# Third step: GpSimd's second rotation and residual sum behind the scatters; the step with two weight splits is the fifth instead of the eighth

## Chip, cores and metric

The kernel runs on one core of one Trainium2 chip. The metric is the device time of one execution in microseconds (us). The engines are TensorE (PE; PEld is its weight load), VectorE (DVE), ScalarE (ACT), GpSimd (POOL) and SyncE (SP), which only issues transfers. Each runs its own instructions in the order of the program and waits on semaphores.

## The reference

One layer of a network in fp32, on 16 sequences of 256 tokens with 256 features:

```python
q, k, v, g = x @ w_q + b_q, x @ w_k + b_k, x @ w_v + b_v, x @ w_g + b_g      # 8 heads of 32
q, k = theta_shift(q, sin, cos), theta_shift(k, sin, cos)                    # rotation by position
sim = einsum('bhnd,bhsd->bhns', q, k / sqrt(32)) * decay_mask                # causal, gamma ** distance
ret = einsum('bhns,bhsd->bhnd', sim, v)
ret = group_norm_per_head(ret) * gn_weight + gn_bias
x = layernorm(x + (silu(g) * ret) @ w_o + b_o)
# feed-forward, 8 experts, each token to one of them, and a shared one
xr = x * sigmoid(top router logit)            # for the chosen expert only
routed = (up(xr) * silu(gate(xr))) @ down_proj[expert]
shared = (silu(x @ shared_gate_w) * (x @ shared_up_w)) @ shared_down_w
out = layernorm(x + shared + routed)
```

## The kernel before

The first phase works on pairs of sequences, 512 tokens, in a software pipeline of ten steps, t = 0 to 9. Step t does for pair t the projections and the rotation, for pair a = t - 1 the attention, group norm and output product, for pair f = t - 2 the first layer norm, the shared feed-forward and the routing. "Third step", or step 3, is t = 2, step n being t = n - 1 throughout: step 5 is t = 4, step 8 is t = 7, step 9 is t = 8. The second phase, from about 361 us, works through 39 slots of 128 routed tokens.

Products are made from a high part, rounded to the short float of TensorE, and a low part, the rest: three products per pair of operands. So each operand is split: ScalarE writes the high part (`x_hi`, `x1_hi`, `h_high`, `y_top`, `down_top`), and VectorE or GpSimd subtracts it (`x_lo`, `x1_lo`, `h_low`, `y_rest`; `down_rest` on GpSimd). VectorE's low parts of `x`, `h` and `y` read two tensors in SBUF, that of `x1` reads one in PSUM and one in SBUF.

The rotation of q and k: VectorE multiplies the projection by two tables (`products`), shuffles one product within heads (`swap(t, g)`, g being the half of the heads), and GpSimd adds the two (`turn(t, g)`, writes `turned`, L977). The similarities of pair t in step t + 1 read `turned`, the first two groups the half g = 0, the last two g = 1. `residual(a)` (GpSimd, L1020) adds the output bias to the pair's input `x_res`; VectorE's `output_sum(a)` adds the output product to it. `group_rstd(a)` (GpSimd, L1009 and L1014) takes `var` to the power -1/2 in two instructions. `take_seats(f)` is `seat_scores` and four indirect transfers (L1077) that write the seats of the pair's tokens to DRAM; they need VectorE's `find_seats`.

The down weights of the eight experts are split once, in the pipeline: SP loads `dn_raw(e)` (L608), ScalarE makes `dn_top`, GpSimd `dn_low` (L1053), SP stores both (L614, L615). There is one buffer of each, so each load waits for the split before it. `PARTED` says which experts' splits stand in which step. A step with one split has it at its end. A step with two has one in the middle and one at its end: ScalarE's `down_top` stands behind `first_norm(f)`, ahead of the second `ret_copy`; GpSimd's `down_rest` stands ahead of `turn(t, 0)`; SP stores and loads again after `x_res` and `x1`, and in t = 7 also after five loads of 1 MB of the experts' gate and up weights. Before the change t = 7 has two.

The order on TensorE in an ordinary step: for each of four groups similarities of pair a, values of the group before and a part of the projection of pair t; then v, the transposes of the attention's result (L1907) and of `x1` (L1925), the gate projection (L1893), the shared gate and up products (`gate_up_shared`, L1731) with the rank product, the transposes of `y` (L2003), the shared down product (L2021) and the output product. t = 2 has no similarities, since those of pair 1 were made in t = 1. t = 8 has no projection.

In t = 2 VectorE's order is `products(2, 0..3)`, `swap(2, 0)`, `swap(2, 1)`, `x1_lo(0)`, `variance(1)`, `x_lo(3)`, then the products of the shared gate and up with `choose`, `group_norm(1)`, `find_seats` and the `h_low`s among them, `gated(1)`, `y_rest(1)`, `shared_sum(0)`, `output_sum(1)`. GpSimd's is `norm_scales(0)`, the low part of the shared down weights, `turn(2, 0)`, `group_rstd(1)`, `turn(2, 1)`, `residual(1)`, `take_seats(0)`, `down_rest(1)`.

Of the kernel before, what the change touches and what calls it, by code (L numbers as in the profile page):

```python
# [35 lines left out]
PAIRS = SEQS // 2  # L36
# [13 lines left out]
RESTS = 3  # L50
LAST = SLOTS - 1
HALF_FF = FF // 2
PARTED = {1: (0,), 2: (1,), 3: (2,), 4: (3,), 5: (4,), 6: (5,), 7: (6, 7)}
SEATS = (EXPERTS - 1) * TOKENS + SLOTS * P
SEAT = 3
EPS = 1e-5
# [6 lines left out]
def build(nc, x, w_q, b_q, w_k, b_k, w_v, b_v, w_g, b_g, w_o, b_o, gn_w, gn_b, router_w,  # L63
          gate_up, down, sh_gate, sh_up, sh_down, x_t, b_qk, w_o_t, b_o_col, rotation, squares, token_seats, free_seats, out):
    ctx = ExitStack()
    with ctx:
# [370 lines left out]
        def has(i):  # L437

            return 0 <= i < PAIRS
# [66 lines left out]
        def _(sp):  # L506
# [47 lines left out]
            def step(t):  # L554
                if t and has(t + 1):

                    sp.wait_ge(sig.xT_lo, KT * (t + 1))
                    sp.dma_start(x_in[:, :, :], x_t[t + 1].rearrange("p (k n) -> p k n", k=KT)).then_inc(sig.xin, 16)
                if t - 1 in PARTED and t < PAIRS:
                    down_parts_out(PARTED[t - 1][-1])  # L560
# [401 lines left out]
        def _(pool):  # L962
# [10 lines left out]
            def turn(t, g):  # L973

                pool.wait_ge(sig.swap_ok, 2 * t + g + 1)
                pool.wait_ge(sig.prod_ok, 4 * t + 2 * g + 2)
                nc.gpsimd.tensor_tensor(turned[:, g, :, :], turned[:, g, :, :], swapped[:, g, :, :], ALU.add)\  # L977
                    .then_inc(sig.turned_ok, 1)
# [101 lines left out]
            def take_seats(p):  # L1080
                seat_scores(p)
                for q in range(TILES):
                    seat_scatter(p, q)
# [3 lines left out]
            for t in range(PAIRS + 2):  # L1087
                a, f = t - 1, t - 2
                if has(f) and t <= PAIRS:
                    norm_scales(f)  # L1090
                if t == 6:
                    expert_rest(EXPERTS - 2, 1)
                if t in PARTED and len(PARTED[t]) > 1:
                    down_rest(PARTED[t][0])
                if t == 2:
                    shared_down_rest()
                if has(t):
                    if t == 1:
                        early_x_lo(t + 1)
                    turn(t, 0)  # L1100
                    if t == 0:
                        early_x_lo(t + 1)
                    if t == 2:
                        group_rstd(a)
                    if t > 2:
                        residual(a)
                    turn(t, 1)
                    if t == 0:
                        rest_of_shared_gu()
                if has(a):  # L1110
                    if t != 2:
                        group_rstd(a)
                    if t < 3 or t == PAIRS:
                        residual(a)
                if has(f) and t <= PAIRS:
                    take_seats(f)
                if t in PARTED:
                    down_rest(PARTED[t][-1])
                if t == PAIRS:
                    norm_scales(a)  # L1120
# [62 lines left out]
        def _(dve):  # L1183
            def x_lo(t):
                for k in range(KT):
                    dve.wait_ge(sig.xT_hi, KT * t + k + 1)
                    nc.vector.tensor_tensor(xT_of(t)[:, 1, k, :], x_in[:, k, :], f32(xT_of(t)[:, 0, k, :]), ALU.subtract)\
                        .then_inc(sig.xT_lo, 1)
# [18 lines left out]
            def swap(t, g):  # L1207
                dve.wait_ge(sig.prod_ok, 4 * t + 2 * g + 2)

                dve.wait_ge(sig.turned_ok, at(2 * (t - 1) + g + 1))  # L1210
                nc.vector.stream_shuffle(swapped[:, g, :, :], cross[:, g, :, :],  # L1211
                                         [(i + HALF) % HD for i in range(HD)]).then_inc(sig.swap_ok, 1)
# [57 lines left out]
            def y_rest(a):  # L1270

                for k in range(KT):
                    dve.wait_ge(sig.yT_top, KT * (a - 1) + k + 1)
                    nc.vector.tensor_tensor(yT_lo[:, k, :], yT[:, k, :], f32(yT_hi[:, k, :]), ALU.subtract)\
                        .then_inc(sig.yT_rest, 1)
# [243 lines left out]
            for t in range(1, PAIRS + 2):  # L1519
                a, f = t - 1, t - 2  # L1520
                if t == 2:
                    products(t, 0)
                    products(t, 1)
                elif has(a):
                    masked(a, 0)
                    if t == PAIRS:
                        statistics(f, [0, 1])
                    elif has(f):
                        statistics(f)
                        moments(f)  # L1530
                    masked(a, 1)
                    if t == PAIRS:
                        statistics(f, [2, 3])
                        moments(f)
                    if has(t):
                        products(t, 0)
                    masked(a, 2)
                    if has(t):
                        products(t, 1)
                    masked(a, 3)  # L1540
                if has(t):
                    if t != 2:
                        swap(t, 0)
                    products(t, 2)
                    products(t, 3)
                    if t == 1:
                        v_biased(t)
                    if t == 2:
                        swap(t, 0)
                    if t > 2:  # L1550
                        v_biased(t, [0])
                    swap(t, 1)
                    if t > 2:
                        v_biased(t, [1])
                if t == 1:
                    masked(t, 0)
                    variance(a)
                    masked(t, 1)
                    masked(t, 2)
                    group_norm(a, [0])  # L1560
                    masked(t, 3)
                    group_norm(a, [1])
                elif t == PAIRS:
                    x1_lo(f)
                    variance(a)
                    expert_lo(0, 2)
                elif has(a):
                    x1_lo(f)
                    variance(a)
                if has(t + 1) and t != 1:  # L1570
                    x_lo(t + 1)
                if t == PAIRS + 1:
                    last_products(f)
                elif has(f):
                    shared_product(f, 0)
                    if t < PAIRS:
                        choose(f)
                        go_on(f)
                        h_low(f, 0)
                        group_norm(a, [0])  # L1580
                        shared_product(f, 1)
                        group_norm(a, [1])
                        h_low(f, 1)
                        shared_product(f, 2)
                        find_seats(f)
                        h_low(f, 2)
                    else:
                        group_norm(a, [0])
                        choose(f)
                        group_norm(a, [1])  # L1590
                        shared_product(f, 1)
                        go_on(f)
                        find_seats(f)
                        gated(a)
                        shared_product(f, 2)
                        for i in range(2):
                            output_sum(a, [i])
                            statistics(a, [2 * i, 2 * i + 1])
                        moments(a)
                    shared_product(f, 3)  # L1600
                    h_low(f, 3)
                    if t == PAIRS:
                        plan_early()

                        dve.wait_ge(sig.nmr_ok, PAIRS)
                        expert_lo(1, 3)
                if has(a) and t < PAIRS:
                    gated(a)
                if t == 1:
                    v_biased(t + 1)  # L1610
                    later_weights_lo()
                if in_parts(a):
                    y_rest(a)
                if has(f):
                    shared_sum(f, 0)
                    if t == PAIRS:
                        x1_lo(a)
                    if t <= PAIRS:
                        shared_sum(f, 1)
                    if t == PAIRS:  # L1620
                        expert_lo(2, 4)
                if t == 1:
                    output_sum(a, [0])
                    statistics(a, [0, 1])
                    output_sum(a, [1])
                    statistics(a, [2, 3])
                    moments(a)
                elif has(a) and t < PAIRS:
                    output_sum(a)
# [721 lines left out]
```

## Time and profile before

| | us |
|---|---|
| median of 3 runs (lowest to highest) | 561.33 (559.33 to 561.43) |
| the profiled execution | 561.59 |
| its span | 559.8 |
| TensorE busy | 538.6 (96%) |
| VectorE busy | 410.0 (73%) |
| GpSimd busy | 338.3 (60%) |
| ScalarE busy | 229.4 (41%) |

The profile is one execution. A line of the time order has the start in us, the duration, engine, line of the kernel, operation, output and inputs, shapes and count, and in brackets the idle time of the engine just before it and what ended it. Ends of matmuls are modelled, so consecutive ones overlap in the record. The granted clock of TensorE is 1.00 at 2.4 GHz and 0.50 at 1.2 GHz.

### The profile page before, as it was taken

The page shows a single profiled execution, that of the slowest core. Times are in us where ns is not written, and L with a number is a line of the kernel's source. Part 1 is how long each engine was busy: PE and PEld are TensorE (multiplying, and loading weights), DVE is VectorE, ACT ScalarE, POOL GpSimd, SP SyncE. Part 2 cuts the span into 40 slices and gives each one's busy share as a digit, 9 for nine tenths or more (in the row PEclk, how much of TensorE's full clock was granted, in tenths as well). Part 3 has the DMA queues.
Part 4 walks back from the last instruction along what each step waited for, and adds up shares of the span by engine and source line. Part 5 has one row for each costly group of instructions (what it writes and reads, how often), then busy time and mean ns, then how long its engine had stood idle before and what let it go on. Part 6 is the DMA issues. An engine that isn't in the chain of part 4 may idle for free.

```text
span 559.8 us, 11796 instructions
## 1 busy us (share of the span) xinstructions
PE 538.6 (96%) x3830; PEld 454.4 (81%) x3830; DVE 410.0 (73%) x892; ACT 229.4 (41%) x410; POOL 338.3 (60%) x330
## 2 busy tenths in 40 slices
PE   8999989999999999999997889999999999999994
PEld 6777778788788788788886678888888888888884
DVE  5896986887887887887974678757866666666664
ACT  4435532454553552552542765133333333333331
POOL 1956695475475575774683385716786556566644
PEclk9999999999999999999998899999999999999998
DMA  8920507605405306304296823765677666666651
GB/s 264 318 93 3 187 1 49 217 0 98 168 1 162 104 2 138 128 0 151 77 358 171 305 109 114 255 198 181 198 184 211 192 183 179 183 198 194 196 181 38
DMA packets 46554, 83.82 MB, mean 150 GB/s; under 512 B 11360, under 2 KB 30576, under 8 KB 46480
## 3 DMA queue, kind: packets, MB, share of 16 engines
q1 hardware_dynamic: 38720, 64.52, 37.4%
q0 software_dynamic: 6112, 15.40, 10.2%
q10 hardware_dynamic: 1664, 3.15, 1.6%
q8 instruction: 33, 0.54, 0.4%
q14 instruction: 25, 0.20, 0.1%
HBM read 61.11 MB, written 22.34 MB: 149 GB/s over the span
## 4 chain that ended last, share of the span: by engine, by line
PE 81%; POOL 5%; issue 5%; DVE 4%; DMA 4%; SPq 1%; ACT 1%; POOLq 0%; DVEq 0%; ACTq 0%
PE duo L1731 42%; PE duo L2190 9%; PE duo L2021 5%; PE duo L1811 4%; DMA dn_raw<-L_ffn_down_proj 4%; PE duo L1836 3%; PE duo L2200 3%; PE duo L1893 3%; PE duo L2025 2%; POOL rstd L1014 2%; PE duo L2011 1%; PE duo L2076 1%; PE duo L2003 1%; PE duo L1925 1%; POOL turned L977 1%
## 5 line engine op out<-in xcount | busy, mean ns | idle before, releaser
L1731 PE MATMUL duo<-w_gu_hi,xsT 128*128 x320 | 107.2, 397 | 0.0
L1731 PE MATMUL duo<-x1T,wsgu 128*128 128x512 f32 x384 | 91.1, 393 | 1.5 <-DVE x1T L1237 1.5
L1731 PEld LDWEIGHTS duo<-x1T,wsgu 128*128 128x128 f32 x384 | 71.4, 188 | 17.1 <-DVE x1T L1237 2.5
L1147 POOL DMA_INDIRECT out_rows<-of,seat x39 | 39.5, 1012 | 56.7 <-DVE of L1688 55.0
L1731 PEld LDWEIGHTS duo<-w_gu_hi,xsT 128*128 128x128 f32 x320 | 59.7, 188 | 11.2
L1731 PE MATMUL duo<-w_gu,xsT 128*128 x160 | 62.0, 388 | 0.0
L1643 DVE SCALAR_TENSOR_TENSOR eh<-duo,seat,e_act 128x512 f32<-128x512 f32 x38 | 28.5, 751 | 39.9 <-PE duo L1731 39.9
L1220 DVE TENSOR_TENSOR sims<-duo,causal 128x512 f32<-128x512 f32 x64 | 41.1, 684 | 21.0 <-ACT sims L719 20.4
L977 POOL TENSOR_TENSOR turned<-turned,swapped 128x1024 f32<-128x1024 f32 x16 | 38.5, 2405 | 29.7 <-DVE swapped L1211 29.7
L1138 POOL DMA_INDIRECT xz<-xz_d,seat x39 | 45.8, 1173 | 8.9 <-issue 8.8
L1077 POOL DMA_INDIRECT seat_d<-stage,place_i x32 | 35.7, 1117 | 18.9 <-DVE place_i L1479 9.6
L719 ACT ACTIVATE sims<-duo 128x256 f32<-128x256 f32 x64 | 21.2, 381 | 62.7 <-PE duo L1811 62.4
L1014 POOL TENSOR_TENSOR rstd<-var_e,minus_half 128x16 f32<-128x16 f32 x16 | 46.4, 2917 | 0.7
L2190 PE MATMUL duo<-w_dn,ehT 128*128 x152 | 46.1, 303 | 0.0
L947 ACT ACTIVATE ehT<-duo 128x512 fp32r<-128x512 f32 x38 | 22.8, 599 | 56.0 <-PE duo L2200 56.0
L2190 PE MATMUL duo<-w_dn,ehT_lo 128*128 x152 | 43.0, 283 | 0.0
L2190 PE MATMUL duo<-dn_rest,ehT 128*128 128x256 f32 x152 | 42.9, 282 | 0.0
L940 ACT ACTIVATE e_act<-duo,seat 128x512 f32<-128x512 f32 x38 | 26.2, 690 | 32.3 <-PE duo L1731 32.3
L1731 PE MATMUL duo<-xT,wqk 128*128 128x512 f32 x144 | 38.8, 408 | 0.5
L2021 PE MATMUL duo<-wsd_s,hT_hi 128*128 128x256 f32 x192 | 36.7, 293 | 2.4 <-DVE hT_lo L1290 2.4
L1811 PEld LDWEIGHTS duo<-turned 32*128 32x128 f32 x512 | 25.8, 191 | 15.1 <-issue 9.0
L1811 PE MATMUL duo<-turned 32*128 32x128 f32 (+1 forms) x512 | 33.3, 359 | 4.2 <-DVE sims L1220 4.0
(214 smaller groups left out, 1292.0 us busy)
## 6 DMA issues: line engine op xcount, KB each, us to landing
dn_rest<-dn_lo_d SPq DMA_DIRECT2D x39, 512.0 KB, 4.5
w_gu<-L_ffn_gate_up_proj SPq DMA_DIRECT2D x8, 1024.0 KB, 9.7
x_in<-x_t SPq DMA_DIRECT2D x8, 512.0 KB, 6.9
x_res<-L_attn_x SPq DMA_DIRECT2D x8, 512.0 KB, 4.0
dn_raw<-L_ffn_down_proj SPq DMA_DIRECT2D x8, 512.0 KB, 9.6
dn_hi_d<-dn_top SPq DMA_DIRECT2D x8, 512.0 KB, 7.5
dn_lo_d<-dn_low SPq DMA_DIRECT2D x8, 512.0 KB, 8.5
xz_d<-zs SPq DMA_DIRECT2D x8, 512.0 KB
```

The lines of the kernel that those rows point to most:

```text
L940: nc.scalar.activation(e_act[:, :], duo[s % 2][:, 0, :], ACT.Silu, scale=f32(seat[:, s, :])[:, 2:3])\
L977: nc.gpsimd.tensor_tensor(turned[:, g, :, :], turned[:, g, :, :], swapped[:, g, :, :], ALU.add)\
L1014: nc.gpsimd.tensor_tensor(rstd[:, half], var_e[:, half], minus_half[:, half], ALU.pow)\
L1077: pool.indirect_dma_start(seat_d, bass.IndirectOffsetOnAxis(ap=place_i[:, q:q + 1], axis=0), stage[:, q, :], None).then_inc(sig.scat, 16)
L1138: pool.indirect_dma_start(xz[:, s % ROWS, :], None, known, bass.IndirectOffsetOnAxis(ap=seat[:, s, 0:1], axis=0))\
L1147: pool.indirect_dma_start(out, bass.IndirectOffsetOnAxis(ap=seat[:, s, 1:2], axis=0), of[:, s % OUTS, :], None).then_inc(sig.out_done[s % ...
L1220: nc.vector.tensor_tensor(sims[:, j % 4, :, 0::2, :], src, mask, ALU.mult).then_inc(sig.s_diag, 1)
L1643: nc.vector.scalar_tensor_tensor(out=eh[:, :], in0=duo[s % 2][:, 1, :], scalar=f32(seat[:, s, :])[:, 2:3], in1=e_act[:, :], op0=ALU.mult, ...
L1731: last = mm(out_, left(a, k), right(b, k), start=start and k == 0 and n == 0, stop=stop and k == kt - 1 and n == len(PASSES) - 1)
L1811: last = mm(sim_duo(a, j)[:, i % 2, SEQ * kb:SEQ * kb + SEQ - P * kb], turned[rows, g, 1, key:key + P], turned[rows, g, 0, key:SEQ * (b + 1)],
L2021: last = mm(duo[2][:, q // 2, D * (q % 2):D * (q % 2 + 1)], left[:, q * P:(q + 1) * P], wsd_s[:, b, n, :], start=n + m == 0, stop=n == FT ...
L2190: last = mm(duo[2][:, 1, 0:D], halves[left][:, f, :], weights[right], start=f + n == 0, stop=f == FT - 1 and n == len(PASSES) - 1)
```

## The change

`PARTED` gives the fifth step (t = 4) the experts 3 and 4, and t = 5, 6, 7 one each. In t = 2 GpSimd does `residual(1)` and `turn(2, 1)` after `take_seats(0)` instead of ahead of it (`residual` before stood behind `turn`, now ahead of it). VectorE does `swap(2, 1)` after `x1_lo(0)` and `variance(1)`, and `x_lo(3)` after `y_rest(1)`, ahead of `shared_sum(0)`. All other steps keep their order. No arithmetic changes.

```diff
-PARTED = {1: (0,), 2: (1,), 3: (2,), 4: (3,), 5: (4,), 6: (5,), 7: (6, 7)}
+PARTED = {1: (0,), 2: (1,), 3: (2,), 4: (3, 4), 5: (5,), 6: (6,), 7: (7,)}
@@ GpSimd
                     if t > 2:
                         residual(a)
-                    turn(t, 1)
+                    if t != 2:
+                        turn(t, 1)
                     if t == 0:
                         rest_of_shared_gu()
                 if has(a):
                     if t != 2:
                         group_rstd(a)
-                    if t < 3 or t == PAIRS:
+                    if t in (1, PAIRS):
                         residual(a)
                 if has(f) and t <= PAIRS:
                     take_seats(f)
+                if t == 2:
+                    residual(a)
+                    turn(t, 1)
                 if t in PARTED:
                     down_rest(PARTED[t][-1])
@@ VectorE
                     if t > 2:
                         v_biased(t, [0])
-                    swap(t, 1)
+                    if t != 2:
+                        swap(t, 1)
                     if t > 2:
                         v_biased(t, [1])
@@
                 elif has(a):
                     x1_lo(f)
                     variance(a)
-                if has(t + 1) and t != 1:
+                if t == 2:
+                    swap(t, 1)
+                elif has(t + 1) and t != 1:
                     x_lo(t + 1)
@@
                 if in_parts(a):
                     y_rest(a)
+                if t == 2:
+                    x_lo(t + 1)
                 if has(f):
                     shared_sum(f, 0)
```

## Rows read from the trace of the kernel before

**Rows 1.** Steps 7 and 8: length, busy (count) per engine, clock, DMA share, GB/s.

```profile
214.05:255.59 41.54, 41.45 (x337) 34.61 (x336) 33.92 (x73) 18.53 (x35) 28.79 (x21) 1.00 0.34 90
255.59:297.12 41.53, 41.44 (x336) 34.60 (x336) 32.50 (x71) 17.59 (x33) 25.57 (x20) 1.00 0.65 227
```

**Rows 2.** Time order of TensorE, third step and start of step 4.

```profile
66.94 8.45 PE L1731 MATMUL duo<-x1T,wsgu 128*128 128x512 f32 x36 [0.83 <-DVE x1T L1237]
...
78.23 1.03 PE L2003 MATMUL duo<-ident,y 128*128 128x128 f32 x8
81.67 0.47 PE L2021 MATMUL duo<-wsd_s,hT_hi 128*128 128x256 f32 x2 [2.40 <-DVE hT_lo L1290]
...
88.97 0.41 PE L1731 MATMUL duo<-wo_s,yT_hi 128*128 128x264 f32 x2
...
91.97 0.94 PE L1811 MATMUL duo<-turned 32*128 32x256 f32 x16
...
97.93 0.94 PE L1811 MATMUL duo<-turned 32*128 32x256 f32 x16
```

**Rows 3.** Time order of TensorE, step 8.

```profile
290.33 1.03 PE L2003 MATMUL duo<-ident,y 128*128 128x128 f32 x8
291.12 0.48 PE L2021 MATMUL duo<-wsd_s,hT_hi 128*128 128x256 f32 x2
...
296.95 0.41 PE L1731 MATMUL duo<-wo_s,yT_hi 128*128 128x264 f32 x2
```

**Rows 4.** Stretches of 1 us, columns as in Rows 1; granted clock third from last.

```profile
84.00:85.00 1.00, 1.00 (x7) 1.00 (x6) 0.97 (x3) 0.87 (x3) 1.00 (x1) 0.50 0.00 0
```

**Rows 5.** Time order of VectorE, third step and start of step 4.

```profile
65.59 1.30 DVE L1237 TENSOR_TENSOR x1T<-duo,x1T 128x512 fp32r<-128x512 f32 x2
...
67.96 1.32 DVE L1187 TENSOR_TENSOR xT<-x_in,xT 128x512 fp32r<-128x512 f32 x2
...
71.74 0.69 DVE L1290 TENSOR_TENSOR hT_lo<-s_act,hT_hi 128x512 fp32r<-128x512 f32 x1
...
75.97 2.27 DVE L1290 TENSOR_TENSOR hT_lo<-s_act,hT_hi 128x512 fp32r<-128x512 f32 x1
...
87.37 0.69 DVE L1298 TENSOR_TENSOR zs<-duo,x 128x512 f32<-128x512 f32 x1 [1.13 <-PE duo L2021]
...
93.36 1.29 DVE L1220 TENSOR_TENSOR sims<-duo,causal 128x512 f32<-128x512 f32 x2 [0.51 <-ACT sims L719]
```

**Rows 6.** Time order of GpSimd, third step.

```profile
68.17 1.27 POOL L1009 TENSOR_SCALAR var_e<-var 128x32 f32<-128x32 f32 x1 [1.25 <-DVE var L1245]
69.52 5.81 POOL L1014 TENSOR_TENSOR rstd<-var_e,minus_half 128x16 f32<-128x16 f32 x2
75.28 2.41 POOL L977 TENSOR_TENSOR turned<-turned,swapped 128x1024 f32<-128x1024 f32 x1
...
89.05 2.41 POOL L1053 TENSOR_TENSOR dn_low<-dn_raw,dn_top 128x1024 fp32r<-128x1024 f32 x1
```

**Rows 7.** The chain that ended last, at the boundary of t = 7 and t = 8.

```profile
283.34 20.25 DMA dn_raw<-L_ffn_down_proj
```

**Rows 8.** Time order of ScalarE, `down_top` in t = 7: mid-step and at its end.

```profile
269.62 1.06 ACT L819 ACTIVATE dn_top<-dn_raw 128x1024 fp32r<-128x1024 f32 x1
...
303.61 1.06 ACT L819 ACTIVATE dn_top<-dn_raw 128x1024 fp32r<-128x1024 f32 x1 [8.99 <-DMA dn_raw<-L_ffn_down_proj]
```

**Rows 9.** Time order of TensorE in t = 8.

```profile
299.96 1.73 PE L1811 MATMUL duo<-turned 32*128 32x256 f32 x20
305.72 1.65 PE L1811 MATMUL duo<-turned 32*128 32x256 f32 x12 [4.04 <-DVE sims L1220]
...
315.12 1.09 PE L1925 MATMUL duo<-ident,x 128*128 128x128 f32 x8
```

**Rows 10.** Time order of SP, start of t = 7.

```profile
258.91 0.77 SPq L608 DMA_DIRECT2D dn_raw<-L_ffn_down_proj  x1
```

**Rows 11.** DMA issues from 126 to 150 us: count, KB each, us to landing.

```profile
dn_raw<-L_ffn_down_proj SPq DMA_DIRECT2D x1, 512.0 KB, 9.8
```

## The prediction

> **What bounds the kernel now.** The first view is the table of steps, one line from each start of the output product to the next [rows 1]. Steps 7 and 8 (t = 6 and 7; step n is t = n - 1 here) take 41.54 and 41.53 us, and TensorE is busy for all but 0.1 us of each. So the ordinary step is TensorE's own length, nothing on another engine matters in it until it is late, and only TensorE's waits can be won back. I looked for those in the time order of TensorE.
>
> In the third step (t = 2) it waits 0.83 us before the gate and up products and 2.40 us before the shared down product, which starts at 81.67 and lasts until 88.97, 7.30 us [rows 2]. In step 8 the same 48 matmuls start 0.79 us after the start of the transposes of `y` (290.33) and last from 291.12 to 296.95, 5.83 us [rows 3]. The reason is the granted clock: it reads 0.50, the 1.2 GHz level, at 84 us, just behind that wait [rows 4]. So a stall costs itself and a slow stretch behind it.
>
> Who is late in the third step? The wait is for an `hT_lo` of VectorE. That engine's chain stands behind the second group norm, which needs GpSimd's `rstd` (69.52 to 75.33), and that needs `variance` and `var_e` [rows 5, 6]. Two rows there are stretched. GpSimd's `var_e` takes 1.27 us at 68.17 and ends with VectorE's `x_lo(3)` (67.96 to 69.28). VectorE's `hT_lo` at 75.97 takes 2.27 us where the one at 71.74 takes 0.69, and it ends 0.55 us behind GpSimd's `turned` (75.28 to 77.69), nearly its own length. An instruction of VectorE with two inputs in SBUF and an elementwise one of GpSimd do not run side by side.
>
> The last view is the boundary of steps 8 and 9: `dn_raw(7)` is issued at 283.34 and takes 20.25 us, behind five loads of 1 MB [rows 7]. ScalarE, which runs in order, stands at `down_top(7)` for it until 303.61, with step 9's `off_diagonal` copies behind [rows 8], and TensorE waits 4.04 us for a mask, until 305.72 [rows 9].
>
> **Third step, the earlier low half.** `swap(2,1)` leaves its place at 64.34, and `x1_lo(0)` starts there instead of at 65.59 [rows 5]; its first operand from ScalarE is ready by then. It ends near 65.65. TensorE's gate projection ends at 66.11 (66.94 less 0.83), and its matmuls overlap by 0.17 (each is recorded at about 0.40, while 36 of them take 8.45), so gate and up can start at 65.94: **1.0 us** [rows 2]. `variance` ends 1.2 us earlier, near 66.9. The shuffle then runs from 66.9 to 68.2, in the hole before the first `s_act` product (69.0), at no cost; without the hole it would cost 1.25.
>
> **Third step, `rstd`.** With `x_lo(3)` gone from beside it, `var_e` needs about 0.3 us. GpSimd ends `turn(2,0)` at 66.9 as before, and `rstd` runs from 67.4 to 73.2 instead of 75.33. `turn(2,1)` is no longer beside `hT_lo`, so the second `hT_lo` ends at 74.5 instead of 78.24. From here I follow the chain with the gate and up products 1.0 us earlier: third `s_act` product done 75.1, `find_seats` 76.7, third `hT_lo` 77.3. TensorE wants it when its transposes of `y` end, at 78.0. So that wait goes whole, 0.7 us to spare: the distance from the start of the transposes to the product falls from 3.44 to 0.79, **2.65 us** [rows 2, 3]. Without an idle stretch the clock stays at 2.4 GHz and the product takes 5.83 instead of 7.30: **1.47 us**. Together 5.1: shared down at 78.1, output product at 83.9, first similarities of step 4 at 86.9 instead of 91.97.
>
> **Third step, what was moved back.** GpSimd now has `seat_scores` (2.7 us from 73.2), the scatters, `residual(1)` and `turn(2,1)`. The seats come at 76.8; scores, four scatters and their gaps now end at 89.05 [rows 6], the scatters being 6 us of it, so they end near 83.1 then. `residual(1)` follows to 86.0, `turn(2,1)` to 88.4, `down_rest(1)` to 90.8, earlier than the 91.5 of now, so SP's queue behind it (two stores of the split, the load of `dn_raw(2)`) is not later. `output_sum(1)` wants the residual at 85.6 and gets it 0.3 us late, TensorE wants the result only at 86.9. `turn(2,1)` is wanted by the third group of similarities, 97.93 now [rows 2] and 92.9 then: 4.5 us of cover, and past it each microsecond would cost one. `x_lo(3)` now stands behind `y_rest(1)`, at 82.3 to 83.6, where VectorE has 1.13 us of idle time before `zs` [rows 5]. Its first user on TensorE, `project(3,0)`, comes at 88; SP's wait for it stands behind `sums_out(0)`, which needs `zs` at 85 anyway. No cost.
>
> **Fifth step, the second split.** `down_top(3)` and `down_rest(3)` come in mid-step; `turn(4,0)`, `residual(3)`, `turn(4,1)` and `rstd` wait behind the 2.4 us of GpSimd, and SP stores and loads 1.5 MB more. Step 8 is the trace's own example of such a step: with its mid-step split it takes 41.53 against 41.54 us [rows 1]. There ScalarE took the split up at 269.62, without waiting [rows 8], 10.7 us after its load was issued at 258.91 [rows 10]. In the fifth step `dn_raw(3)` lands 9.8 us after its issue [rows 11], so it is in time by 0.9 us. I take 0. The bounds are -0.3 and +1.5: `x_lo(5)`, whose like step 8 lacks, takes 1.3 us of VectorE and may use up the spare time.
>
> **Eighth step, one split.** `dn_raw(7)` is now loaded at the step's start, ahead of the five 1 MB loads, and step 9 begins with a free ScalarE. In step 4 the first mask of VectorE starts at 93.36, 1.4 us behind the first similarities (91.97), and takes some 0.6 [rows 2, 5]. The same from 299.96 gives TensorE its mask at 302.1 instead of 305.72: **3.6 us**. Behind it step 9 now runs at the slow clock: 12 matmuls of the similarities take 1.65 us, 16 take 0.94 at full clock [rows 9, 2]. I walked the four groups (similarities 0.65, copy 0.4, two masks 1.25, values 0.8) at full clock: the transposes of `x1` come 7.6 us behind the first mask, at 309.7, where it is 9.40 now (305.72 to 315.12) [rows 9]: **1.8 us** more. Bounds: 0 if the clock falls in the 1 us of idle time that stays, 2.7 if every matmul halved and nothing else held. I take the walk's value. What is issued late in step 9 (two loads of 1 MB, `x_res(7)`) hangs on `x1_ok` and moves with it. The stores of split 7 go out at 298.7, and SP is past them before `x1_ok`: no new wait.
>
> **Sum.** 5.1 + 3.6 + 1.8 = 10.5 us. The profiled execution took 561.59 (span 559.8 and 1.8 around it), which gives 551.1. It is 0.3 above the median of the runs, 561.33, which would give 550.8. I say **551.0**.
>
> **Rival 1, the port.** Two-input instructions of the two engines shut each other out [rows 5, 6]. `residual(1)` and `turn(2,1)`, 2.4 us each, now fall near `y_rest` and `x_lo(3)`. If the residual gets in ahead of the second half of `x_lo(3)` (83.1 against 82.95, near enough), VectorE waits to 85.5, `zs` and `output_sum` slide, and the similarities start at 88.3 instead of 86.9: 1.4 us, 2.4 if both long instructions get in. That is 552.4 to 553.4.
> The Trainium skill, "SBUF — State Buffer", section "Who interferes with whom", states this more widely: a VectorE instruction with two SBUF inputs contends with any GpSimd instruction that reads SBUF; its section on the two sides adds that the pair is held for the whole instruction. By that rule the 2.9 us `rstd` instructions would shut out `hT_lo` too, and the third step would keep much of its stall, about 555 in all. The trace speaks against so wide a reading: `hT_lo` at 71.74 takes 0.69 us beside an `rstd` [rows 5, 6]. I give it 0.02 within this rival.
>
> **Rival 2, the clock.** Step 9 keeps short waits. If the clock falls there anyway, 1.8 us are not won: 552.8.
>
> **Rival 3, the fifth step.** The second split is not hidden: `rstd` late, a wait before the shared down product, and the slow clock behind it as in the third step now, 1 to 2.7 us: 552 to 553.7.
>
> **Rival 4, given back.** The slot phase needs expert weights. If their arrival sets its start, the 5.4 us of step 9 come back as a wait there: 556.4. Against it: TensorE waits for no weights now.
>
> **Rival 5, slower.** ScalarE could wait for `dn_raw(3)` in the middle of the fifth step, with `ret_copy` and the group norm behind it, the kind of wait that step 9 loses. Beyond a landing of 10.7 us each microsecond costs about one. At the longest of the trace, 20.25, it would end at 560.5; it is slower than 564 only from a landing of 24 us on, and at 26 it ends at 566.3. Against it: that longest load had 5 MB in front, this one has half a megabyte of `x_in` and two stores, as today.
>
> **How the numbers follow.** Forecast 0.55 (549.3 to 552.3 by the bounds of the clock and the fifth step), rivals 1 to 3 0.14, 0.11 and 0.08, rival 4 0.04; both gains eaten, so that it stays within half a per cent (rival 5 at 20 us among it), or a change that does nothing, 0.04; slower 0.04. Half a per cent is about what a measurement of this kernel can tell from no change. The range, 549.3 to 554.2, leaves out rival 4 and what lies beyond. Faster 0.92, same 0.04, slower 0.04.
>
> **What would show it.** In the profile of after: gate and up products of the third step at 65.9, `rstd` ended by 73.3, the shared down product without a wait at 78.1 and 5.8 us long, granted clock 1.00 from 80 to 90, `turn(2,1)` ended before 92; no `dn_top` that waits for a load; the step 9 mask at its similarities plus 2.1 us. Wrong would be: a two-input instruction of VectorE of over 2 us between 78 and 88, a wait for `hT_lo` in the fifth step, or a wait of TensorE before the first slot.

## The result and the profile after

| | us |
|---|---|
| changed kernel, median of 5 runs (lowest to highest) | 558.34 (557.94 to 558.90) |
| kernel before, measured beside it, 5 runs | 560.82 (559.33 to 561.43) |
| ratio, with its 95% interval | 0.9968 (0.9953 to 0.9984) |
| profiled execution, its span | 558.90, 557.1 |

The change makes the kernel 2.5 us faster by the medians and a third of one per cent by the ratio of the runs (0.9953 to 0.9984). The forecast was 551.0, with a range of 549.3 to 554.2: wrong by 7 us.

First the table of stretches of the kernel after, with the columns of [rows 1]: from the output product of the third step to that of step 4, on to that of step 5, and from the one of step 8 to the shared products of step 10. The first line starts 0.12 us behind the product's first matmul (83.46).

```profile
83.58:133.68 50.10, 44.20 (x336) 36.26 (x334) 41.03 (x75) 19.92 (x36) 28.07 (x21) 0.90 0.24 75
133.68:175.22 41.54, 41.45 (x337) 34.62 (x336) 33.79 (x73) 19.87 (x37) 27.27 (x21) 1.00 0.43 127
...
299.95:340.99 41.04, 37.31 (x284) 29.83 (x283) 31.75 (x79) 24.67 (x36) 19.68 (x21) 1.00 0.48 173
```

The fifth step, with its second split, takes 41.54 us, as forecast [rows 1]. The stretch from step 8's output product on, 41.04 us, holds the gain of step 9. The line at 83.58 is the one out of order: 50.10 us where steps take 41.5, TensorE busy for only 44.20, the granted clock 0.90 on the mean. TensorE in that stretch and before it:

```profile
65.69 8.32 PE L1740 MATMUL duo<-x1T,wsgu 128*128 128x512 f32 x36
...
76.84 1.03 PE L2012 MATMUL duo<-ident,y 128*128 128x128 f32 x8
77.63 0.48 PE L2030 MATMUL duo<-wsd_s,hT_hi 128*128 128x256 f32 x2
...
83.46 0.41 PE L1740 MATMUL duo<-wo_s,yT_hi 128*128 128x264 f32 x2
...
92.43 1.66 PE L1820 MATMUL duo<-turned 32*128 32x256 f32 x16 [5.89 <-DVE x_res L1315]
```

Against [rows 2]: both waits of the third step are gone, and its output product starts at 83.46 instead of 88.97, 5.5 us early. Then TensorE stands for 5.89 us, and the similarities of step 4 start at 92.43, later than the 91.97 of before. They run at half the clock, 1.66 us for 16 instead of 0.94. What it waits for, on VectorE and GpSimd:

```profile
80.49 1.36 DVE L1278 TENSOR_TENSOR yT_lo<-yT,yT_hi 128x512 fp32r<-128x512 f32 x2
81.77 8.53 DVE L1191 TENSOR_TENSOR xT<-x_in,xT 128x512 fp32r<-128x512 f32 x2
90.22 1.27 DVE L1302 TENSOR_TENSOR zs<-duo,x 128x512 f32<-128x512 f32 x2
```

```profile
81.60 1.09 POOL L1077 DMA_INDIRECT seat_d<-stage,place_i  x1 [0.31 <-issue]
82.71 2.41 POOL L1020 TENSOR_TENSOR x_res<-x_res,bias_o 128x1024 f32<-128x1024 f32 x1
85.07 2.38 POOL L977 TENSOR_TENSOR turned<-turned,swapped 128x1024 f32<-128x1024 f32 x1
87.40 2.34 POOL L1053 TENSOR_TENSOR dn_low<-dn_raw,dn_top 128x1024 fp32r<-128x1024 f32 x1
```

The two halves of `x_lo(3)` take 8.53 us together (1.32 in [rows 5]): 0.69 the first, 7.93 the second, counted alone. The second ends 0.56 us after `dn_low` does (89.74). It was shut out by three instructions of GpSimd in a row, `residual(1)`, `turn(2,1)` and `down_rest(1)`, though its record starts at about 82.4, ahead of the first of them. None of GpSimd's three is stretched. `zs` and `output_sum` stand behind it on VectorE, and the similarities wait for `output_sum`. The granted clock, in stretches of 1 or 2 us:

```profile
86.00:88.00 2.00, 0.54 (x5) 0.32 (x3) 2.00 (x1) 0.00 (x0) 2.00 (x2) 1.00 0.00 0
88.00:90.00 2.00, 0.00 (x0) 0.00 (x0) 2.00 (x1) 0.00 (x0) 1.74 (x1) 0.68 0.00 0
...
97.00:98.00 1.00, 1.00 (x12) 0.85 (x16) 0.41 (x5) 0.00 (x0) 0.49 (x3) 0.50 1.05 430
98.00:99.00 1.00, 1.00 (x20) 0.55 (x16) 0.00 (x1) 0.42 (x2) 0.90 (x1) 0.53 0.98 387
```

The clock is at its lower level, 1.2 GHz, from about 89 to 99. From the first similarities of step 4 to its v products it is 15.89 us (92.43 to 108.32) where it was 13.33 (91.97 to 105.30): 2.56 us for the clock. So 5.5 us won by the output product, 6.0 lost until the similarities, 2.6 in the slow stretch behind: the third step's part of the change costs 3.0 us by step 4's v products.

Step 9 on TensorE, after, beside [rows 9]:

```profile
302.80 1.73 PE L1820 MATMUL duo<-turned 32*128 32x256 f32 x20
304.93 0.92 PE L1820 MATMUL duo<-turned 32*128 32x256 f32 x12 [0.40 <-DVE sims L1224]
...
312.43 1.09 PE L1934 MATMUL duo<-ident,x 128*128 128x128 f32 x8
```

From the first similarities to the transposes of `x1` it takes 9.63 us instead of 15.16. The wait for the mask is 0.40 us, and the clock stays at 1.00. (Another wait, ahead of the last values, is 0.83 us where it was 0.91.) That is 5.5 us won, and with 3.0 lost it is the 2.5 of the result. From these transposes to the end the two kernels take the same time, 244.67 and 244.68 us.

### The profile page after: what moved, and what is told of

It is laid out like the page before. It is cut to its first block, busy times and chain, and to the rows that moved or that the text cites. A ratio compares the mean times of both kernels' runs of the same rounds, so it can differ in the third digit from the quotient of the medians.

```text
span 557.1 us, 11796 instructions
## 1 busy us (share of the span) xinstructions
PE 537.1 (96%) x3830; PEld 453.8 (81%) x3830; DVE 414.3 (74%) x892; ACT 229.6 (41%) x410; POOL 337.7 (61%) x330
## 4 chain that ended last, share of the span: by engine, by line
PE 81%; issue 6%; POOL 5%; DMA 3%; SPq 2%; DVE 2%; ACT 0%; POOLq 0%; DVEq 0%; ACTq 0%
PE duo L1740 46%; PE duo L2199 10%; PE duo L2030 4%; PE duo L1820 3%; PE duo L1845 3%; PE duo L2209 3%; PE duo L1902 3%; PE duo L2034 2%; POOL rstd L1014 2%; PE duo L2020 1%; DMA x_in<-x_t 1%; DMA rot<-rotation 1%; PE duo L2085 1%; PE duo L1934 1%; PE duo L2012 1%
## 5 line engine op out<-in xcount | busy, mean ns | idle before, releaser
L1740 PE MATMUL duo<-xT,wqk 128*128 128x512 f32 x144 | 40.1, 418 | 0.4
L2030 PE MATMUL duo<-wsd_s,hT_hi 128*128 128x256 f32 x192 | 35.3, 285 | 0.0
```

What stands on the lines that cost most here:

```text
L1740: last = mm(out_, left(a, k), right(b, k), start=start and k == 0 and n == 0, stop=stop and k == kt - 1 and n == len(PASSES) - 1)
L2030: last = mm(duo[2][:, q // 2, D * (q % 2):D * (q % 2 + 1)], left[:, q * P:(q + 1) * P], wsd_s[:, b, n, :], start=n + m == 0, stop=n == FT ...
```

## The experiments

Two theories. The port: a VectorE instruction with two inputs in SBUF can't run beside an elementwise one of GpSimd, and where GpSimd has several in a row it waits for the row. Against it: `x_lo(3)` is slow at its new place for a reason of its own (its operands, or the other part of the change), and GpSimd is only its neighbour in time. Each kernel was measured beside the kernel before, whose median lay at 560.7 to 561.3 in all of them.

**Each part alone.** The kernel before with only the new `PARTED`:

```diff
-PARTED = {1: (0,), 2: (1,), 3: (2,), 4: (3,), 5: (4,), 6: (5,), 7: (6, 7)}
+PARTED = {1: (0,), 2: (1,), 3: (2,), 4: (3, 4), 5: (5,), 6: (6,), 7: (7,)}
```

> The kernel before with the second split moved from step 8 to step 5 and nothing else. If the two parts of the change are independent, this alone wins what step 9 won in the profile of after, 5.5 us (from the first similarities of step 9 to its transposes of x1: 9.63 us against 15.16 before), so about 555.3 against 560.8, and step 5 costs nothing. If instead the second split in step 5 only looks free because something later is late anyway, the gain is under 4 us.

Measured: 554.71, ratio 0.9883 (0.9845 to 0.9922), 6.6 us faster. Step 9 goes from its first similarities (298.00) to its transposes of `x1` (307.63) in 9.63 us, exactly as in the changed kernel, and step 5 costs nothing. The profiled execution, 554.06, is 7.5 us below that of the kernel before, and what goes beyond 5.5 is in the third step, which this edit doesn't touch. Its wait is 2.43 us, 2.40 in the kernel before, but this time no slow clock follows:

```profile
81.50 0.47 PE L2021 MATMUL duo<-wsd_s,hT_hi 128*128 128x256 f32 x2 [2.43 <-DVE hT_lo L1290]
87.32 0.41 PE L1731 MATMUL duo<-wo_s,yT_hi 128*128 128x264 f32 x2
```

```profile
84.00:85.00 1.00, 1.00 (x11) 1.00 (x10) 0.97 (x3) 0.92 (x2) 1.00 (x1) 1.00 0.00 0
```

The shared down product takes 5.82 us where it took 7.30 [rows 2], the clock reading 1.00 at 84 us where it read 0.50 [rows 4]. In these two traces the same wait of 2.4 us is once followed by the slow clock and once not.

The changed kernel with the old `PARTED`, so the third step's edits alone:

> The changed kernel with the second split back in step 8, so only the third step's edits. Theory (the port): VectorE's x_lo(3) is shut out by three GpSimd instructions in a row, which costs 8.3 us of step 4 against 5.5 won in step 3, so this is 2.7 to 3.0 us slower than before, about 563.7, with one x_lo of about 8 us in its trace. Rival (the two parts act together: the stretched x_lo needs the loads of the new PARTED): it is faster than before, about 555.5.

Measured: 564.20, ratio 1.0050 (1.0032 to 1.0067), 2.9 us slower, with `x_lo(3)` at 8.51 us and a wait of 5.91 on TensorE. The two parts add up to the whole within 1.2 us (6.6 won and 2.9 lost, against 2.5 won), less than the 1.5 us by which the slow clock of the third step comes and goes. The third step's part is the harm, and the theory's figure holds.

**GpSimd waits for `x_lo(3)`.** One wait, ahead of the row:

```diff
                 if t == 2:
+                    pool.wait_ge(sig.xT_lo, KT * 4)
                     residual(a)
                     turn(t, 1)
```

> The changed kernel, with GpSimd waiting for x_lo(3) before residual(1) in step 3. Theory (the port): x_lo(3) then takes 1.3 us in all, residual starts at about 83.2 instead of 82.7, first similarities of step 4 at about 86.9 instead of 92.4, no slow clock behind: 8 us faster than the changed kernel, about 550.5. Rival (x_lo(3) at this place is slow for another reason, its operands or the matrix engine's reads of xT): x_lo stays near 8 us, GpSimd now waits for it, and the kernel is slower than the changed one, 560 or more.

Measured: 550.36, ratio 0.9801 (0.9763 to 0.9840). VectorE and GpSimd of this kernel, then TensorE:

```profile
82.00 1.29 DVE L1192 TENSOR_TENSOR xT<-x_in,xT 128x512 fp32r<-128x512 f32 x2
83.21 1.39 DVE L1303 TENSOR_TENSOR zs<-duo,x 128x512 f32<-128x512 f32 x2
```

```profile
83.38 2.39 POOL L1020 TENSOR_TENSOR x_res<-x_res,bias_o 128x1024 f32<-128x1024 f32 x1 [0.46 <-DVE xT L1192]
```

```profile
86.75 0.94 PE L1821 MATMUL duo<-turned 32*128 32x256 f32 x16
```

GpSimd idles for 0.46 us, its row starts 0.67 us later than in the changed kernel, and the kernel is 8.0 us faster. The similarities start at 86.75 without a recorded wait and at full clock; the prediction had 86.9. `x_lo(3)` is not slow in itself.

**`x_lo(3)` elsewhere.** The row stays as it is, and `x_lo(3)` goes right behind `swap(2,1)`:

```diff
                 if t == 2:
                     swap(t, 1)
+                    x_lo(t + 1)
...
-                if t == 2:
-                    x_lo(t + 1)
                 if has(f):
                     shared_sum(f, 0)
```

> The changed kernel with x_lo(3) on VectorE right behind swap(2,1), ahead of the first s_act product, as near to its old place as the new order has; GpSimd's new order stays. Theory (the port, and only between elementwise instructions of GpSimd): x_lo runs beside rstd in 1.3 us, ends near 69.0 and delays the s_act product by 0.5 us at most, the third step keeps its gain, about 551. By the wider reading (any GpSimd instruction that reads SBUF holds the port for its whole length) x_lo is shut out by rstd for up to 5 us, and the kernel is at 555 or more.

Measured: 550.28, ratio 0.9801 (0.9763 to 0.9840). Of the kernels with one outcome only, this and the one with the wait are the fastest, and faster than both kernels of this case. `x_lo(3)` is beside `rstd` there:

```profile
66.75 5.81 POOL L1014 TENSOR_TENSOR rstd<-var_e,minus_half 128x16 f32<-128x16 f32 x2
```

```profile
67.44 1.26 DVE L1191 TENSOR_TENSOR xT<-x_in,xT 128x512 fp32r<-128x512 f32 x2
```

It takes 1.26 us, so `rstd`, which reads SBUF for 5.8 us on record, shuts nothing out. That decides against the wide reading, that an instruction of VectorE with two SBUF inputs is shut out by any of GpSimd that reads SBUF. It is the rule in the Trainium skill, "SBUF — State Buffer", section "Who interferes with whom", as the prediction weighed it.

**How many instructions of the row count.** The same wait, between `residual(1)` and `turn(2,1)`, and then between `turn(2,1)` and `down_rest(1)`:

```diff
                     residual(a)
+                    pool.wait_ge(sig.xT_lo, KT * 4)      # first kernel
                     turn(t, 1)
+                    pool.wait_ge(sig.xT_lo, KT * 4)      # second kernel, in place of the other
```

> The changed kernel with GpSimd waiting for x_lo(3) between residual(1) and turn(2,1). Theory (a VectorE instruction that meets a row of GpSimd's elementwise instructions waits for the whole row, and gets in only where GpSimd stands): the second half of x_lo(3) waits for residual alone, until 85.1, and takes about 3.2 us; similarities of step 4 at about 87.7, 1 us later than with the wait ahead of residual, about 551.5. Rival (it is shut out by a fixed time, not by the instructions): it stays near 8 us, with GpSimd standing idle behind residual.

> The changed kernel with GpSimd waiting for x_lo(3) between turn(2,1) and down_rest(1). Theory (the whole row): x_lo's second half waits for residual and turn, until 87.4, and takes about 5.6 us; similarities of step 4 at about 90, 2.4 us before those of the changed kernel; the time 553 to 556, by whether the clock falls behind TensorE's wait of 3.5 us. Rival (it would be served between residual and turn, and only down_rest does the harm): x_lo takes 3.2 us and the time is 551.5, as with the wait ahead of turn.

Measured: 552.28, ratio 0.9852 (0.9806 to 0.9899), and 555.19, ratio 0.9916 (0.9865 to 0.9966). `x_lo(3)` in the two:

```profile
81.94 3.91 DVE L1192 TENSOR_TENSOR xT<-x_in,xT 128x512 fp32r<-128x512 f32 x2
```

```profile
81.64 6.23 DVE L1192 TENSOR_TENSOR xT<-x_in,xT 128x512 fp32r<-128x512 f32 x2
```

With the wait ahead of the row, behind one instruction, behind two, and without it, `x_lo(3)` takes 1.29, 3.91, 6.23 and 8.53 us, and the kernel 550.4, 552.3, 555.2 and 558.3. Each instruction of GpSimd ahead of its first pause adds about its length (2.6, 2.3 and 2.3 us). The similarities of step 4 start at 86.75, 87.98, 90.01 and 92.43. In the third and the fourth kernel the slow clock follows TensorE's wait, of 3.59 and 5.89 us, and adds to the time; behind the 1.27 us of the second it doesn't come. (The halves' own 3.2 and 5.6 us in the expectation are the second half alone, which took 3.31 and 5.62.) The rival that it would be served between `residual` and `turn` fell, and so did the one of a fixed time.

**What lets an instruction in between.** In the kernel before an `hT_lo` was served between `turn` and `residual` [rows 5, 6]. Six kernels look for the difference, three of them first. One has `turn` ahead of `residual` in the moved row, the next `x_lo(3)` behind both shared sums, so that it is issued in mid-row, and the third has both:

```diff
                 if t == 2:
-                    residual(a)
                     turn(t, 1)
+                    residual(a)
```

```diff
                     if t <= PAIRS:
                         shared_sum(f, 1)
+                    if t == 2:
+                        x_lo(t + 1)
```

> The changed kernel with turn(2,1) ahead of residual(1), the order that the third step had before, where a waiting hT_lo was served between the two (it ended 0.55 us behind turn and residual took 2.81 instead of 2.40). Theory (the whole row): no difference, x_lo's second half 8 us, about 558. Rival (what matters is which instruction stands next in the row): it is served between turn and residual, x_lo takes 3.2 us, and the time is near 551.5.

> The changed kernel with x_lo(3) behind both shared sums, so that it is issued at about 84.3, in the middle of GpSimd's row, not 0.3 us ahead of it. Theory (the whole row): both halves wait until 89.7 and end near 91; similarities at 92 to 93, about 558. Rival (only an instruction that GpSimd's row overtakes while it runs is kept out for the row; one that is issued while GpSimd holds the port is served at its next boundary, as the hT_lo of the third step before was): first half served at 85.1, second at 87.5, x_lo ends near 88.1, similarities near 90, 553 to 556.

> The changed kernel with both moves: turn(2,1) ahead of residual(1), and x_lo(3) behind both shared sums, so that it is issued at about 84.7 while turn runs, with residual and down_rest behind: the nearest to the hT_lo of the kernel before, which was issued beside turn and served between turn and residual. Theory (the whole row): first half waits until 90.1 and takes 6 us, as with the other order of the two. Rival (what was served before was the pair turn, residual with an instruction issued beside turn): first half served at 85.5, takes 1.4 us, similarities of step 4 earlier by 2 us or more.

Measured: 558.24 (ratio 0.9968, 0.9945 to 0.9992), 557.64 (0.9953, 0.9931 to 0.9975) and 557.66 (0.9940, 0.9924 to 0.9955). `x_lo(3)` of the first, then of the other two:

```profile
82.11 8.49 DVE L1191 TENSOR_TENSOR xT<-x_in,xT 128x512 fp32r<-128x512 f32 x2
```

```profile
84.68 6.62 DVE L1191 TENSOR_TENSOR xT<-x_in,xT 128x512 fp32r<-128x512 f32 x2
```

```profile
83.98 6.60 DVE L1191 TENSOR_TENSOR xT<-x_in,xT 128x512 fp32r<-128x512 f32 x2
```

All wait for the whole row. Neither the order of the two decides, nor whether the instruction is issued ahead of the row or inside it. Next the changed kernel with GpSimd's old order in the third step, and the same with `x_lo(3)` moved to where VectorE issues beside `turn`:

```diff
-                    if t != 2:
-                        turn(t, 1)
+                    turn(t, 1)
...
-                    if t in (1, PAIRS):
+                    if t < 3 or t == PAIRS:
                         residual(a)
...
-                if t == 2:
-                    residual(a)
-                    turn(t, 1)
```

```diff
                         group_norm(a, [1])
+                        if t == 2:
+                            x_lo(t + 1)
                         h_low(f, 1)
```

> The changed kernel with GpSimd's order of the third step as it was before (turn(2,1) and residual(1) ahead of the scatters); VectorE keeps the new order. It asks what the GpSimd half of the change is worth. turn then runs from 72.8 to 75.2 and residual to 77.6, and the second hT_lo is issued at 73.5 beside turn. If it is served between turn and residual, as in the kernel before, it ends at 75.8 and the shared down product starts about 1 us later than in the changed kernel (77.6), near 78.5; if it waits for the whole row, as x_lo(3) does in the changed kernel, it ends at 78.2 and the product starts near 81. Later only down_rest(1) is left to meet y_rest and x_lo(3), up to 2.4 us. So 551 to 553.5 by the first, 554 to 557 by the second.

> The kernel with GpSimd's old order and VectorE's new one, with x_lo(3) moved ahead of the second hT_lo, so that x_lo(3) is what VectorE issues beside turn(2,1), with residual(1) behind turn. In the run without this move an hT_lo at this place was served between turn and residual (it ended 0.56 us behind turn, and residual took 2.84 us). If the place in GpSimd's queue decides, x_lo's first half is served there too and takes about 2.3 us, the second waits for residual. If x_lo itself (its two operands) decides, both halves wait until residual has ended near 77.3, and the first takes over 4 us. The time is about 553 to 556 either way.

Measured: 552.26, ratio 0.9852 (0.9825 to 0.9880), and 556.06 in its one run. In the first, `hT_lo` is served between the two again (73.16 to 75.43, `turn` ending at 74.87); in the second so is the first half of `x_lo(3)`, and `residual` is the one that is stretched:

```profile
73.56 2.27 DVE L1187 TENSOR_TENSOR xT<-x_in,xT 128x512 fp32r<-128x512 f32 x1
```

```profile
72.87 2.41 POOL L977 TENSOR_TENSOR turned<-turned,swapped 128x1024 f32<-128x1024 f32 x1
75.23 2.82 POOL L1020 TENSOR_TENSOR x_res<-x_res,bias_o 128x1024 f32<-128x1024 f32 x1
```

So it isn't the operands: the same `x_lo(3)` gets in here and not there. Its second half gets in at the next boundary too, behind `residual`, after 2.86 us. The first of the two also prices GpSimd's half of the change: with the row left ahead of the scatters, and VectorE's new order, the kernel is 1.9 to 2.0 us slower than the best, and 6.1 faster than the change as made. Last, the third kernel of above (`turn` first, `x_lo(3)` in mid-row) with a pause ahead of `down_rest(1)`, which makes a row of two behind the scatters:

```diff
                 if t == 2:
                     turn(t, 1)
                     residual(a)
+                    pool.wait_ge(sig.xT_lo, KT * 4)
```

> The changed kernel with turn ahead of residual and x_lo(3) behind the shared sums, now with GpSimd waiting for x_lo(3) between residual(1) and down_rest(1), so that the row behind the scatters has only two elementwise instructions. If the length of the row decides, x_lo's first half is served at the end of turn, near 84.8, and takes 1.4 us. If what stands ahead of the row decides (scatters here, rstd in the kernel before), it waits for both, until 87.1, and takes 3.6 us; the second half runs while GpSimd stands. The time is about 552 to 554.

Measured: 552.89 in its one run; the first half of `x_lo(3)` takes 3.73 us, through `turn` and `residual`. The row's length doesn't decide. Two things are left. One is the row's surroundings: behind `rstd` and ahead of `seat_scores` a waiting instruction was let in at its first boundary (kernel before, `PARTED` alone, and the two kernels with the old order), behind the scatters never, at fourteen boundaries in the traces of eight kernels. The other is the moment of issue, which no run separates from it: in all four kernels where it was let in, the waiting instruction starts 0.69 us behind `turn`, and those kept out start 0.3 us ahead of the row or 1.6 us behind its start. Which of the two it is, and by what mechanism, stays open.

**Another instruction in the same place.** `x_lo(3)` ahead of `y_rest(1)`:

```diff
+                if t == 2:
+                    x_lo(t + 1)
                 if in_parts(a):
                     y_rest(a)
-                if t == 2:
-                    x_lo(t + 1)
```

> The changed kernel with x_lo(3) ahead of y_rest(1) instead of behind it. Theory (any VectorE instruction with two SBUF inputs that meets GpSimd's row at 82.7 waits for all of it): x_lo takes 1.3 us, and it is the second half of y_rest that takes about 8 us; the output product, which needs it, starts near 90.5 instead of 83.5, TensorE waits 7 us there, and the clock falls behind: 5 to 7 us slower than the changed kernel, 563 to 566. Rival (x_lo(3) itself is what is slow): the time does not rise and y_rest takes 1.4 us.

> The kernel with x_lo(3) ahead of y_rest(1) once more, in more runs: its two runs gave 550.18 and 559.65, and in the profiled one y_rest ended at 82.7, 0.25 us ahead of residual, because the fourth scatter had taken 1.50 us instead of 1.09. Theory: two outcomes and nothing between, near 550 where residual comes later than y_rest's second half, and 559 to 561 where it comes earlier and y_rest waits for the row. Rival (the slow run had another cause): the runs lie together, near 550.

Measured: 550.18 and 559.65 in the first two runs, then seven: 550.01, 550.06, 550.18, 550.60, 550.76, and 559.53, 560.22. The first expectation, 563 to 566, was too slow by about 3 us or more even for the bad outcome; the second held. These are two outcomes of one race. VectorE and GpSimd of a run at 550.18 and then of the one at 559.53:

```profile
81.44 1.29 DVE L1278 TENSOR_TENSOR yT_lo<-yT,yT_hi 128x512 fp32r<-128x512 f32 x2
```

```profile
81.45 1.50 POOL L1077 DMA_INDIRECT seat_d<-stage,place_i  x1 [0.30 <-issue]
82.98 2.39 POOL L1020 TENSOR_TENSOR x_res<-x_res,bias_o 128x1024 f32<-128x1024 f32 x1
```

```profile
81.65 8.52 DVE L1278 TENSOR_TENSOR yT_lo<-yT,yT_hi 128x512 fp32r<-128x512 f32 x2
```

```profile
81.66 0.96 POOL L1077 DMA_INDIRECT seat_d<-stage,place_i  x1 [0.30 <-issue]
82.65 2.37 POOL L1020 TENSOR_TENSOR x_res<-x_res,bias_o 128x1024 f32<-128x1024 f32 x1
```

A fourth scatter longer by 0.54 us lets `y_rest` end (82.73) before `residual` starts (82.98); otherwise its second half is caught and TensorE waits 6.74 us for it. By the records it is `y_rest` itself that makes the scatter longer, since its first half starts within 0.01 us of it. At 550.18 the scatter ends 0.83 us behind that half (82.12). At 559.53 the scatter isn't held, 0.96 us, and the half takes 0.74 instead of 0.69. Scatters that start beside a low part of VectorE end 0.83 to 0.88 us behind it in many steps of the traces, as here in step 4 of the changed kernel:

```profile
128.64 0.69 DVE L1294 TENSOR_TENSOR hT_lo<-s_act,hT_hi 128x512 fp32r<-128x512 f32 x1 [0.70 <-ACT hT_hi L765]
```

```profile
128.70 1.49 POOL L1077 DMA_INDIRECT seat_d<-stage,place_i  x1 [0.30 <-issue]
130.50 1.01 POOL L1077 DMA_INDIRECT seat_d<-stage,place_i  x1 [0.30 <-issue]
```

It is `y_rest`, not `x_lo(3)`, that takes 8.5 us: of the two instructions with two SBUF inputs, the one that stands in that place is caught.

## Why the prediction was wrong

**The failed step** is "Third step, what was moved back", where `x_lo(3)` was given "No cost", and with it the size of rival 1. The prediction named the mechanism, the two instructions and the moment: the residual at 83.1 against the second half of `x_lo(3)` at 82.95 (82.71 and 82.4 in the trace). It mis-sized it three times. It had 1.4 us for one instruction of GpSimd that gets in and 2.4 for two; the instruction waits for the row, and `down_rest(1)`, moved up behind the two, makes the row 7.0 us long. It put nothing for the slow clock behind the stall, 2.6 us more. And it gave the collision 0.14, its margin being 0.15 us, which is no margin: an even chance would have been nearer. Rival 1's 552.4 to 553.4 is what one held instruction costs, as the kernel with the wait ahead of `turn` shows (552.28). Two cost 4.8 us and not 2.4 (555.19 against 550.36), and the whole row costs 8.0.

The evidence for the shorter wait was sound but single: the `hT_lo` of the kernel before, served at a boundary. The experiments show that this doesn't carry over to a row behind the scatters.

**Third step, earlier low half and `rstd`: right.** Gate and up products at 65.69 (65.94 forecast, the step itself running 0.25 us ahead), shared down product 0.79 us behind the transposes of `y` and 5.83 us long, output product 5.5 us early (5.1 forecast). `rstd` ended at 72.85 (73.2).

**Fifth step: right**, no cost. **Step 9: right**, 5.5 us for the 5.4 of the sum, of which the wait is 3.6 and the clock and the hand-offs 1.9. The 7.6 us of its walk don't follow from the four figures named with it; the trace has 7.50 (304.93 to 312.43). Rivals 2, 3, 4 and 5 didn't come: the clock stayed at 1.00 through step 9, step 5 took 41.54 us, the stretch behind step 9 kept its length, and `dn_raw` landed in 9.1 us at most. The bounds named for the clock and the fifth step give 549.8 to 554.3 and not 549.3 to 552.3, which changes nothing here.

**The sum** of the prediction, 551.0, is what the kernel does when the collision is taken out: 550.36 with the wait and 550.28 with `x_lo(3)` moved. Its terms were sized rightly, and the one priced at nothing cost 8.

**The clock** behind the wait of the third step (1.47 us in the sum) was taken as certain. One trace of the same wait has it (2.40 us, then 7.30 for the product) and one doesn't (2.43, then 5.82). It is a term with two values.

## What to carry to other kernels

Before two-input elementwise work of GpSimd is moved, list what VectorE does with two SBUF inputs in the new window (and its copies within SBUF, see below), and price a meeting at the whole row of GpSimd's instructions up to its next pause, plus the slow clock if TensorE waits for it. Where the two come close to each other (0.3 us here), order them with a semaphore: here a wait that idled GpSimd for 0.46 us was worth 8.0.

## What the runs showed of the hardware

- A VectorE `tensor_tensor` with both inputs in SBUF, 0.69 us alone, took 7.93 us beside three GpSimd `tensor_tensor`s in a row, 5.62 beside two and 3.31 beside one, though its record starts about 0.3 us ahead of GpSimd's first. GpSimd's are not stretched by it.
- It was served at a boundary inside the row only where the row stood behind `rstd` and it was issued 0.69 us behind the start of `turn`; the instruction of GpSimd behind the boundary then took 2.81 to 2.84 us instead of 2.4. Which of the two matters, and why, is open.
- It goes the other way too. GpSimd's `var_e`, 0.30 us alone, took 1.27 us beside the two halves of `x_lo(3)` in the kernel before and ended 0.16 us behind the second: it wasn't served between them either.
- Power instructions of GpSimd (128x16, 2.9 us each) and its indirect transfers delayed no such VectorE instruction that started while they ran (1.26 us and 1.36 us for two), but for 0.05 us in one case. They can be delayed by one: a scatter that starts beside it takes up to 1.50 us instead of 1.0, and a power instruction of 128x4 that started 0.09 us behind an `hT_lo` took 1.46 us instead of 1.01 (`x_lo(3)` beside `turn`, one trace).
- Two SBUF inputs aren't needed. A VectorE copy of 128x8 within SBUF, 0.16 us alone, takes 1.12 or 1.13 us in step 9 in all sixteen traces and ends 0.03 us behind `residual`. In the changed kernel:

```profile
323.85 1.13 DVE L1462 COPY start<-start 128x8 f32<-128x8 f32 x1
```

```profile
322.58 2.38 POOL L1020 TENSOR_TENSOR x_res<-x_res,bias_o 128x1024 f32<-128x1024 f32 x1
```

- VectorE instructions with one input in PSUM ran beside `residual(1)` at full speed: the two `zs`, from 83.21 on, took 0.68 and 0.69 us in the kernel with the wait.
